# Attention logits as extra columns of the projection's weight matrix, one row tile per bank

### Which function is being tuned?

```python
def _L0_gnn_ref(h, src, dst, W, att):
    z = jnp.einsum('ni,hoi->hno', h, W)
    a_src, a_dst = (att[:, :DOUT], att[:, DOUT:])
    e_src = jnp.einsum('hno,ho->hn', z, a_src)
    e_dst = jnp.einsum('hno,ho->hn', z, a_dst)
    e = e_src[:, src] + e_dst[:, dst]
    e = jnp.where(e > 0, e, NEG_SLOPE * e)
    ...  # softmax over the edges of each node, weighted sum of z[src]
x = x + _L0_gnn_ref(_layernorm(x, axis=-1), src, dst, L0_gnn_W, L0_gnn_att)
x = x + _L0_ffn_ref(_layernorm(x, axis=-1)[None], ...)[0]
x = x + _L1_gnn_ref(_layernorm(x, axis=-1), edge_index, ...)
x = x + _L1_ffn_ref(_layernorm(x, axis=-1)[None], ...)[0]
```

### Which lines change?

The two logit columns of a head are put ahead of its 64 columns of the weight matrix: `wT` gets 4 x 66 = 264 columns (ZW = 66), and `wa` goes. Each row tile has one pair of matmuls (one for each half of the features) and a bank of its own, the tiles going round three banks. ScalarE evicts tile by tile, 25 times, logits included; a slot of `arena` holds 4 x 67 numbers (logits, 64 columns, a one), and the rows in DRAM are as long. VectorE copies the logits out of `arena` after the last eviction instead of out of `ps_w` after the last matmul. The later readers of `z` skip the first two columns.

```diff
@@ -39,6 +39,8 @@
 HI_MASK = -4096
 X2 = 2 * F
 D1 = DH + 1
+ZW = DH + 2
+Z1 = ZW + 1
 W3 = 3 * D1
 WP = W3 + 1
 ARENA = T * HEADS * 2 * WP
@@ -181,12 +183,11 @@
     KSPLIT = ((0, 112), (112, KROWS))
     with scope(nc, k) as (sb, pb, sem):
         X = k.X
-        zs = k.arena[:, :].bitcast(FP32).rearrange("p (t s) -> p t s", t=T)[:, :, 0:HEADS * D1]
+        zs = k.arena[:, :].bitcast(FP32).rearrange("p (t s) -> p t s", t=T)[:, :, 0:HEADS * Z1]
         HT = sb("hT_batch", [128, 2, KF, QB], FP32)
         w_rows = sb("w_rows", [128, KF, F], FP32)
-        wT = sb("wT", [128, KF, F], FP32)
+        wT = sb("wT", [128, KF, HEADS, ZW], FP32)
         att = sb("att_columns", [128, KF, 2 * HEADS], FP32)
-        wa = sb("w_att", [128, KF, 2 * HEADS], FP32)
         st = sb("bn_st", [P, U, 6], FP32)
         mv = sb("bn_mv", [P, T, 2], FP32)
         std = sb("std", [P, T], FP32)
@@ -248,7 +249,6 @@
         stats_done, std_done = sem("stats_done"), sem("std_done")
         h_ready, t_ready, ht_ready = sem("h_ready"), sem("t_ready"), sem("ht_ready")
         z_ready, z_free, z_done, z_stored = sem("z_ready"), sem("z_free"), sem("z_done"), sem("z_stored")
-        logits_done = sem("logits_done")
         es_done, esT_psum, esT_done, es_stored = sem("es_done"), sem("esT_psum"), sem("esT_done"), sem("es_stored")
         ends_done, ends_psum, diag_done, limits_psum = sem("ends_done"), sem("ends_psum"), sem("diag_done"), sem("limits_psum")
         key_ready, key_stored = sem("key_ready"), sem("key_stored")
@@ -278,7 +278,7 @@
                                  bass.AP(first.tensor, first.offset, [[step, n], [SEG, KSEG], [1, width]])).then_inc(key_stored, 16)
                 for i in range(U):
 
-                    sp.wait_ge(z_done, 3 * (i + 1))
+                    sp.wait_ge(z_done, U * (i + 1))
                     for lo_, hi_ in SPLIT:
                         sp.dma_start(k.z_dram[i * U:(i + 1) * U, lo_:hi_].rearrange("t p h c -> p t (h c)"),
                                      zs[lo_:hi_, i * U:(i + 1) * U, :]).then_inc(z_stored, 16)
@@ -339,7 +339,7 @@
                         v.tensor_scalar(X[:, t, :], X[:, t, :], mv[:, t, 0:1], rstd[:, t:t + 1], ALU.subtract, ALU.mult).then_inc(h_ready, 1)
 
                 v.memset(eps[:, :], EPS)
-                v.memset(zs.rearrange("p t (h c) -> p t h c", h=HEADS)[:, :, :, DH:D1], 1.0)
+                v.memset(zs.rearrange("p t (h c) -> p t h c", h=HEADS)[:, :, :, ZW:Z1], 1.0)
 
                 dve.wait_ge(loaded, 96)
                 v.scalar_tensor_tensor(out=key[:, :], in0=dst_i[:, :], scalar=float(N), in1=src_i[:, :], op0=ALU.mult, op1=ALU.add)
@@ -404,8 +404,8 @@
                 v.tensor_reduce(out=span1[:, :], in_=more[:, :], axis=AXX, op=ALU.max)
                 v.drain().then_inc(short_ready, 1)
 
-                dve.wait_ge(logits_done, 1)
-                both = ps_w[0:P, :, :].rearrange("p q f -> p (q f)")[:, 0:T * 2 * HEADS].rearrange("p (t j h) -> p t j h", j=2, h=HEADS)
+                dve.wait_ge(z_done, T)
+                both = zs.rearrange("p t (h c) -> p t c h", h=HEADS)
                 v.tensor_copy(k.es[:, :, :], both[:, :, 0, :])
                 v.tensor_copy(k.ed[:, :, :], both[:, :, 1, :])
                 v.tensor_copy(ed_h[:, :, :].rearrange("p h t -> p t h"), both[:, :, 1, :])
@@ -469,22 +469,21 @@
                         act.wait_ge(t_ready, 3 * i + b + 1)
                         if i > 1:
 
-                            act.wait_ge(z_ready, 3 * (i - 2) + b + 1)
+                            act.wait_ge(z_ready, U * (i - 2) + tiles[-1] + 1)
                         n = len(tiles)
                         a.activation(HT[:, i % 2, :, tiles[0] * P:(tiles[0] + n) * P].rearrange("p q (u c) -> p u q c", c=P),
                                      ps_t[:, b, 0:n * KF * P].rearrange("p (u q c) -> p u q c", u=n, c=P), ACT.Copy).then_inc(ht_ready, 1)
 
                 def z_out(i):
-                    for b, tiles in enumerate(BANKS):
-                        act.wait_ge(z_ready, 3 * i + b + 1)
-                        n = len(tiles)
-                        a.activation(zs.rearrange("p t (h c) -> p t h c", h=HEADS)[:, i * U + tiles[0]:i * U + tiles[0] + n, :, 0:DH],
-                                     ps_z[0:P, b, 0:n * F].rearrange("p (t h c) -> p t h c", t=n, h=HEADS), ACT.Copy).then_inc(z_done, 1)
+                    for t in range(i * U, (i + 1) * U):
+                        act.wait_ge(z_ready, t + 1)
+                        a.activation(zs.rearrange("p t (h c) -> p t h c", h=HEADS)[:, t, :, 0:ZW],
+                                     ps_z[0:P, t % 3, 0:HEADS * ZW].rearrange("p (h c) -> p h c", h=HEADS), ACT.Copy).then_inc(z_done, 1)
 
                 roots(0)
                 act.wait_ge(wt_psum, 1)
-                a.activation(wT[:, :, :], ps_w[:, :, :], ACT.Copy)
-                a.activation(wa[:, :, :].rearrange("p q c -> p (q c)"), ps_z[:, 0, 0:WAC], ACT.Copy)
+                a.activation(wT[:, :, :, 2:ZW], ps_w[:, :, :].rearrange("p q (h c) -> p q h c", h=HEADS), ACT.Copy)
+                a.activation(wT[:, :, :, 0:2], ps_z[:, 0, 0:WAC].rearrange("p (q j h) -> p q h j", q=KF, j=2), ACT.Copy)
                 a.drain().then_inc(wt_ready, 1)
                 roots(1)
                 transposed(0)
@@ -537,18 +536,15 @@
                 def products(i):
                     for b, tiles in enumerate(BANKS):
                         pe.wait_ge(ht_ready, 3 * i + b + 1)
-                        if i:
-
-                            pe.wait_ge(z_done, 3 * (i - 1) + b + 1)
-                        for s, u in enumerate(tiles):
+                        for u in tiles:
                             t = i * U + u
+                            if t >= 3:
+
+                                pe.wait_ge(z_done, t - 2)
                             for q in range(KF):
-                                t_.matmul(ps_w[0:P, :, :].rearrange("p q f -> p (q f)")[:, t * 2 * HEADS:(t + 1) * 2 * HEADS],
-                                          HT[:, i % 2, q, u * P:(u + 1) * P], wa[:, q, :], start=(q == 0), stop=(q == KF - 1))
-                            for q in range(KF):
-                                last = t_.matmul(ps_z[0:P, b, s * F:(s + 1) * F], HT[:, i % 2, q, u * P:(u + 1) * P], wT[:, q, :],
-                                                 start=(q == 0), stop=(q == KF - 1))
-                        last.then_inc(z_ready, 1)
+                                last = t_.matmul(ps_z[0:P, t % 3, 0:HEADS * ZW], HT[:, i % 2, q, u * P:(u + 1) * P],
+                                                 wT[:, q, :, :].rearrange("p h c -> p (h c)"), start=(q == 0), stop=(q == KF - 1))
+                            last.then_inc(z_ready, 1)
 
                 transposes(0)
                 pe.wait_ge(wt_ready, 1)
@@ -556,10 +552,8 @@
                     transposes(i)
                     products(i - 1)
                 products(U - 1)
-                t_.drain().then_inc(logits_done, 1)
-
                 pe.wait_ge(cut_ready, 1)
-                pe.wait_ge(z_done, 3 * U)
+                pe.wait_ge(z_done, T)
                 pe.wait_ge(ht_ready, 3 * U)
                 transpose_cuts(t_, k, rq, lo, ps_q, ps_l).then_inc(cut_psum, 1)
                 pe.wait_ge(short_ready, 1)
@@ -695,7 +689,7 @@
                 def scale(t):
 
                     dve.wait_ge(first_done, t + 1)
-                    v.tensor_tensor(out=full[:, :, :, :], in0=zs[:, bass.ds(t, 1), :].rearrange("p a (h c) -> p (a h) c", h=HEADS).unsqueeze(2)
+                    v.tensor_tensor(out=full[:, :, :, :], in0=zs[:, bass.ds(t, 1), :].rearrange("p a (h c) -> p (a h) c", h=HEADS)[:, :, 2:Z1].unsqueeze(2)
                                     .to_broadcast([P, HEADS, 2, D1]),
                                     in1=src_exp[:, bass.ds(t, 1), :, :].rearrange("p a h e -> p (a h) e").unsqueeze(3)
                                     .to_broadcast([P, HEADS, 2, D1]), op=ALU.mult).then_inc(scaled, 1)
@@ -1157,7 +1151,7 @@
 
                         sp.wait_ge(pv_done, TT * h + t + 1 - last_use(t, RC, TT) + TT)
                         sp.dma_start(cnt[:, t % RC, :], planes[t // T][(t % T) * P:(t % T + 1) * P, :]).then_inc(cz_in[t % RC], 16)
-                        sp.dma_start(zt[:, t % RC, :], k.z_dram[t % T, :, bass.ds(h, 1), :].rearrange("p a c -> p (a c)")).then_inc(cz_in[t % RC], 16)
+                        sp.dma_start(zt[:, t % RC, :], k.z_dram[t % T, :, bass.ds(h, 1), 2:Z1].rearrange("p a c -> p (a c)")).then_inc(cz_in[t % RC], 16)
 
             @block.vector
             def _(dve):
@@ -3153,7 +3147,7 @@
     def dram(name, shape, dt):
         return nc.dram_tensor(name, shape, dt, kind="Internal").ap()
 
-    k.z_dram = dram("z_dram", [T, P, HEADS, D1], FP32)
+    k.z_dram = dram("z_dram", [T, P, HEADS, Z1], FP32)
     k.es_dram = dram("es_dram", [T, HEADS, P], FP32)
     k.ed_dram = dram("ed_dram", [HEADS, T, P], FP32)
     k.key_win = dram("key_win", [SROWS, WIN], FP32)
```

### What does the profiler show before the change?

How to read it: one execution, slowest core, us unless ns; L and a number is a source line. 1 busy time by engine, 2 the same in 40 slices (tenths; PEclk the granted TensorE clock), 3 DMA queues, 4 the chain that set the end, 5 groups by cost and what they waited for, 6 DMA issues and landing times. The chain is left out here.

```text
span 1767.3 us, 35592 instructions
## 1 busy us (share of the span) xinstructions
PE 1590.3 (90%) x11957; PEld 1399.6 (79%) x11957; DVE 1068.9 (60%) x1881; ACT 1095.2 (62%) x2024; POOL 81.8 (5%) x116
## 2 busy tenths in 40 slices
PE   5777677599999999998999799999999999999697
PEld 4666666599999999996666599997779999777465
DVE  5598898679999999997455411122322112677662
ACT  1377778688888888885333466656665555567221
POOL 3000000000000000002000100000000000111213
PEclk9888898799999999998999999999999999999899
DMA  7315555345121221303000144445554444557212
GB/s 203 95 62 169 160 160 154 96 129 141 25 68 46 58 62 38 75 1 76 13 1 0 41 111 122 123 108 140 129 136 125 124 122 108 146 155 175 70 28 55
DMA packets 137572, 170.06 MB, mean 96 GB/s; under 512 B 20374, under 2 KB 129099, under 8 KB 137448
## 3 DMA queue, kind: packets, MB, share of 16 engines
q1 hardware_dynamic: 127538, 155.61, 32.7%
q0 software_dynamic: 6368, 9.36, 2.1%
q10 hardware_dynamic: 3542, 3.46, 0.8%
HBM read 114.58 MB, written 53.76 MB: 95 GB/s over the span
## 5 line engine op out<-in xcount | busy, mean ns | idle before, releaser
L1611 PE MATMUL ps_sets<-arena,kinds_mem 125*125 125x195 bf16 (+1 forms) x2500 | 447.2, 247 | 24.6 <-DVE kinds_mem L1370 16.7
L1354 ACT ACTIVATE kinds_mem<-ed_rows,es_mask 125x625 bf16<-125x625 f32 x500 | 367.0, 810 | 59.2 <-PE ps_sets L1617 31.0
L1617 PE MATMUL ps_sets<-arena,kinds_mem 125*125 125x195 bf16 (+1 forms) x2300 | 396.9, 248 | 0.0
L1611 PEld LDWEIGHTS ps_sets<-arena,kinds_mem 125*125 125x125 bf16 x2500 | 342.5, 137 | 31.6 <-DVE kinds_mem L1370 23.6
L2800 ACT ACTIVATE onewide<-ring 125x625 fp32r (+1 forms) x325 | 222.5, 720 | 168.7 <-PE oneps L2517 95.0
L1617 PEld LDWEIGHTS ps_sets<-arena,kinds_mem 125*125 125x125 bf16 x2300 | 308.2, 134 | 0.0
L2489 PE MATMUL oneps<-onewide,parts_a 125*128 125x376 f32 (+1 forms) x2000 | 293.1, 308 | 8.3 <-DVEq L2580 8.3
L2489 PEld LDWEIGHTS oneps<-onewide,parts_a 125*128 125x128 f32 x2000 | 291.2, 190 | 9.2 <-DVEq L2578 8.7
L2517 PE MATMUL oneps<-oneparts_b,onewide 125*125 125x512 f32 x1000 | 234.6, 395 | 0.0
L2517 PEld LDWEIGHTS oneps<-oneparts_b,onewide 125*125 125x125 f32 x1000 | 184.5, 185 | 48.6 <-DVE onefull L2652 1.9
L1362 DVE TENSOR_TENSOR kinds_mem<-kinds_mem,blk 125x2500 bf16<-125x2500 bf16 x120 | 182.4, 1520 | 33.9 <-ACT kinds_mem L1354 28.8
(11 more groups left out here) (451 smaller groups left out, 1903.8 us busy)
## 6 DMA issues: line engine op xcount, KB each, us to landing
ring<-counts SPq DMA_DIRECT2D x50, 683.6 KB
ring<-countsT SPq DMA_DIRECT2D x40, 683.6 KB
countsT<-kinds_mem SPq DMA_DIRECT2D x25, 683.6 KB
blk<-counts SPq DMA_DIRECT2D x20, 546.9 KB
counts<-blk SPq DMA_DIRECT2D x3, 3418.0 KB
counts<-kinds_mem SPq DMA_DIRECT2D x2, 3418.0 KB
ed_rows<-ed_dram SPq DMA_DIRECT2D x16, 273.4 KB
ring<-countsT SPq DMA_DIRECT2D x10, 410.2 KB
```

The source lines that it names most:

```text
L1354: return k.nc.scalar.activation(kinds_of(k)[:, slot, 0, :], k.ed_b[:, h, :], ACT.Relu, scale=MASK_SCALE, bias=k.es_mask[:, t, h:h + 1])
L1611: t_.matmul(out[0], kind[0], z[0], start=(t == 0), stop=False)
L1617: last = t_.matmul(out[1], kind[1], z[1], start=False, stop=(t == T - 1))
```

### What were the times without the change?

| | before |
|---|---|
| median of 3 executions | 1770.72 us (1768.19 to 1774.01) |
| profiled execution, span | 1767.3 us |
| TensorE matmul busy | 1590.3 us (90%) |
| TensorE weight load busy | 1399.6 us (79%) |
| VectorE busy | 1068.9 us (60%) |
| ScalarE busy | 1095.2 us (62%) |

### What did the forecast say?

The prediction took TensorE to bound the kernel in the projection, roughly 33 to 70 us; 9.0 - 0.7 - 0.4 = 7.9 us saved, everything behind following the phase's end, gave 1762.5 us, between 1757 and 1767.5 us.

### What happened to the run time?

Change in run time: -0.71%.

| | before | after |
|---|---|---|
| median | 1774.01 us (5 runs; 1770.72 for the first three) | 1760.21 us (5 runs) |
| ratio, 95% interval | | 0.9929, 0.9915 to 0.9942 |
| profiled execution, span | 1767.3 us | 1758.7 us |

A second timing of the changed kernel on one chip with the experiments gave 1760.65 us against 1771.1 us (29 runs of the kernel before). The medians lie 10.4 us apart; the ratio, 0.9935 (0.9923 to 0.9948), amounts to 11.5 us, between 9.2 and 13.6.

A forecast was written before the change was run, and what follows sets the result against it.

The forecast's parts named there:

- Removing a tile's narrow run: Projection, on TensorE: dropping the narrow logit products' own run saves 0.36 us a tile, 25 x 0.36 = 9.0 us.
- Eight more columns in the wide run: Projection, wide products on TensorE: 8 columns added to 256 cost 0.03 us a tile, 0.7 us over 25 tiles.
- 25 evictions of one tile: Projection, ScalarE: evictions of about 0.4 us, under half the 0.97 us tile time; with three banks no stall expected.
- The tail: End of the projection: logit copies start on the last eviction, about 70.46 instead of 70.06 us; up to 0.4 us lost.
- A little more may come from the first tiles: Start of the projection: the first tiles run slower than later ones and may add some gain; no size given.
- The rival: Matmul-bound stages behind the projection: clock down one per cent over 1,400 us, gain eaten, about 1776 us; slower given 0.04.

### Why was the prediction right?

The prediction was 1762.5 us, between 1757 and 1767.5, 8 us less than before, with 0.70 for a gain over 0.3%. Measured were 1760.21 us and a ratio of 0.9929 (0.9915 to 0.9942), and in a second timing 0.9935 (0.9923 to 0.9948).

**The main cause: the narrow logit matmuls were a second set of weight loads, on the engine that bounds the projection.** The kernel before loaded each row tile as weights once for 256 columns and again for 8. With only those 8-column matmuls put back into the changed kernel, unread, it took 1773.25 us against 1760.65 us, and the ratio to the kernel before was 1.0009 (1.0000 to 1.0018): the whole gain was gone. The tile time on TensorE was 0.89 us with the change, 1.33 us with the matmuls back, 1.30 us before. The runs show that these matmuls were the cost; that it was their loads is read from the trace, where loads and narrow passes stand 0.11 us apart.

Point by point:

- *Removing a tile's narrow run (its four 8-column passes) saves 0.36 us, 9.0 us over 25 tiles.* Right in mechanism, too small in size: it was 0.44 us, 11.0 us in all. The prediction took the time from the start of the narrow matmuls to the start of the wide ones. But weight loads follow each other 0.11 us apart, and an 8-column pass hides none, so four passes cost four loads; the last load stretches the first wide pass behind, and the wide run takes 0.97 us beside a narrow one and 0.89 us alone. That term read the cost off the run's own rows and left 0.08 us in its neighbour's. The Trainium skill, "TensorE: Matmul & The Clock Gate", section "LDWEIGHTS (loading the stationary operand)", puts the nanoseconds of a load at its columns divided by 1.2; for 125 columns that makes 104 ns, an estimate. The trace agrees by the spacing at the fast pace, where loads in a row start some 110 ns apart; a single load is recorded at 0.19 us, and among the slow first passes two loads in a row started 0.21 us apart (33.73 and 33.94 us in the kernel before).
- *Eight more columns in the wide run cost 0.03 us a tile, 0.7 us in all.* Right. With the narrow run beside it the wide run took 0.94 us with 256 columns and 0.97 us with 264. With 88 zero columns added a tile took 1.18 us instead of 0.89 us, and the kernel 1768.31 us instead of 1760.65 us: 0.84 ns a column and pass.
- *25 evictions of one tile instead of 15 of up to two stall nothing.* Right. With only the bank layout and the evictions changed, the kernel took 1772.97 us, ratio 1.0004 (0.9995 to 1.0013), with the tile still at 1.30 us.
- *The tail, the chain from the last eviction to the count phase, loses up to 0.4 us, since the logits are copied later.* Nearly right. It lost 0.46 us between the last eviction and the count phase (9.03 us before, 9.49 us after).
- *A little more may come from the first tiles.* Not in the profiles of the two kernels: there the first group of five tiles gave 0.90 us (7.29 us before, 6.39 us after), a steady group 2.05 us (41.66 to 49.23 us before, 40.01 to 45.53 us after, transposes included). Four steady groups and the first, less the tail, are 4 x 2.05 + 0.90 - 0.46 = 8.64 us, and the phase is 8.65 us shorter (first product to count phase, 46.13 us before and 37.48 us after). The first group depends on when the matmuls reach their fast pace: 1.6 us after the first product in the profile of before, 3.9 us after it in both profiles of the change. With the bank layout alone it was 4.8 us; there the first group took 8.84 us, and the phase was 10.2 us longer than with the change. With all five groups at the steady difference the change is worth 5 x 2.05 - 0.46 = 9.8 us, an estimate.
- *The rival, a granted clock that falls by one per cent over 1,400 us of matmuls behind the phase.* It didn't come. It rested on reading the page's digits as 0.8 to 0.9 throughout. The page gives the clock in tenths for 40 slices of 44 us; the two rows are those of the kernel before and of the change:

```profile
PEclk9888898799999999998999999999999999999899
...
PEclk9788888699999999999999899999999999999899
```

A 9 can stand for the full clock: between 400 and 800 us the granted clock reads 1.00 in both kernels, the full level of 2.4 GHz, with 384.84 us of matmul time before and 384.69 us after. Most of the digits below 9 stand in the first eight slices (350 us), and in three of these the change reads a tenth less; in two of the three the kernel with only the bank layout does too. The time from the count phase to the end was 1687.9 us before and 1688.7 and 1688.9 us in two profiles of the change, longer by a microsecond at most and not by the 14 us of that rival; the mean clock of whole executions was 0.954 to 0.962 with either kernel.

The view of stretches, 400 to 800 us, of the kernel before (engines' busy time, granted clock, DMA share, GB/s):

```profile
400.00:800.00 400.00, 384.84 (x4452) 378.82 (x4450) 368.14 (x400) 342.50 (x516) 0.00 (x0) 1.00 0.22 55
```

and of the change, profiled again:

```profile
400.00:800.00 400.00, 384.69 (x4448) 378.69 (x4449) 367.51 (x398) 343.05 (x515) 0.00 (x0) 1.00 0.20 52
```

That the forecast of 7.9 us came so near to the 8.65 us of the two profiles is luck: an undersized term (2.0 us too little) met a profile of before whose early pace hid 1.15 us (2.05 - 0.90). With the measured terms the sum is 11.0 - 0.7 - 0.46 = 9.8 us. The second timing gives 10.4 us by medians and 9.2 to 13.6 us by the ratio's interval, which holds 9.8. What stays open is whether another microsecond is gained outside the phase: behind it the profiles show none, their scatter there is of that size (1687.9 us before, 1690.7 us with the bank layout alone, two kernels that take equally long), and no run isolated it.

### What carries over to other kernels?

Where TensorE bounds a stretch, two matmuls that load the same weights for different columns are worth joining: here an 8-column pass cost a whole weight load, 0.11 us, and 8 columns in a run of their own cost more (0.44 us a tile) than 88 in the run beside it (0.29 us). Price such a run by the whole period with and without it, not by the rows of the run, since its last weight load shows up in the neighbour's first pass. Before a single trace is taken as the measure of a gain of half a per cent, see whether its first matmuls sped up at the same moment as in other runs.

### What did the hardware show beside this?

The first matmuls of the projection run at about half the pace of the later ones: in the kernel before a narrow run was followed by its wide run after 0.71 us at 33 us and after 0.36 us later, and ten transposes took 2.32 us at first and 1.23 us later. TensorE had been idle for 2.60 us just ahead of them, waiting for ScalarE's copies. The view of stretches reads a granted clock of 1.00 there too and doesn't show the step. The list of clock stretches in the trace only begins with the faster passes: at 34.9 us in the profile of before, 36.5 us in both of the change, 37.2 us with the narrow matmuls put back, 37.8 us with the bank layout alone, 35.5 us with 88 more columns. That the slow passes ran at the lower level of 1.2 GHz is thus read from their durations. Between the kernel before and the one with the bank layout alone, which take equally long, the step came 3.2 us later after the first product, and the first group took 1.55 us longer (7.29 and 8.84 us).
